# Sums first, the second embedding behind the first projections, maxima and exponentials ahead of the second projection

## The chip, the cores and the metric

One Trainium2 chip runs the same program on 8 cores, four to a die, and no core talks to another. Each core takes 2 of the 16 sequences. The metric is the device time in microseconds (us) of the slowest core, as the median of several executions. A core has a matrix engine (TensorE, PE in the rows; PEld is its weight load), a vector engine (VectorE, DVE), a scalar engine (ScalarE, ACT), GpSimd (POOL) and SyncE (SP), which here only issues transfers (DMA). Each runs its own list of instructions in order and waits on semaphores.

## The reference

Two layers on x of 16 x 256 tokens x 256 features. The first scales x by its root mean square and modulates it with an embedding of the condition, whose weights are rounded to three values and whose input is rounded to 8 bits. The second is a transformer block with 16 heads of 16 dims.

```python
# layer 0, for each sequence; c is its condition (256)
cq = round(c * 127/max|c|) / (127/max|c|)
s  = 1 / mean|w_proj|;  wq = clip(round(w_proj * s), -1, 1) / s      # 512 x 256
scale, shift = split(cq @ wq.T + b_proj)
x = x * rsqrt(mean(x*x) + 1e-6) * rms_weight * (1 + scale) + shift
# layer 1
a1 = c @ ada1_w + ada1_b                                              # shift, scale
h = layer_norm(x, ln1) * (1 + a1.scale) + a1.shift
q, k, v = heads(h @ wq + bq), heads(h @ wk + bk), heads(h @ wv + bv)
q, k = rotary(q), rotary(k)
attn = softmax(q @ k.T / 4, masked)                                   # 256 x 256, 16 heads
x = x + (attn @ v) @ wo + bo
h = layer_norm(x, ln2) * (1 + a2.scale) + a2.shift                    # a2 from c @ ada2_w
x = x + gelu(h @ w1 + b1) @ w2 + b2
```

## The kernel before

A core holds its 512 tokens as four tiles T of 128 tokens: T = 2b + t, with b the sequence (0, 1) and t the tile in it. Every engine's instructions are written out by hand in one list per engine, so the order of the code is the order of the work; semaphores alone tie the lists together. PSUM has eight banks: s1 and s2 of two each, `po`, and `mb` 0 to 2.

Matrix products of full precision are made of three fast ones: each operand is split into a rounded upper part (`_hi`) and the rest (`_lo`), and hi*hi, lo*hi and hi*lo are summed (`mm_parts`). So every weight and every activation costs a cast for its upper part and a subtraction for its lower one.

The list of work ahead of the attention groups, in stages:

- **The head.** SP loads `wp` (the projection of layer 0, 512 KB), `ident`, x of sequence 0, `condT` (the condition turned, by 2-column rows), `ada1`, `vec`, the qkv weights, x of sequence 1 and the rest, in this order. POOL issues the load of `brow`, the row of biases. ACT splits off the upper part of `brow` and sums half of |wp| (L527), DVE makes its lower part (L614, two calls for the embedding's and for q and k's half), sums the other half of |wp| (L629) and rounds the condition (L619 to L631). PE adds both sums over the partitions with `all_ones` (tile `s<-w_st`), DVE takes the mean and the bounds from it (L635 to L637) and rounds the weights in two halves (L602, L608; `w_quant`). PE multiplies them into the embeddings: `embedding(0)` for sequence 0, `embedding(1)` for sequence 1, each two halves, scale and shift. `modulation(0)` is c @ ada1_w, four column blocks of tiny products.
- **The first normalisation.** `modulate(b)` on DVE makes the gain row (L664), scales both tiles of x by the inverse root mean square and the gain (L669) and adds the shift (L674). `norm_stats`, `norm_mean` (L679 to L696), POOL's inverse root (L317) and `norm_apply` (L704) give xh; PE transposes it (L970); `affine` applies the modulation (L714) and casts and splits it (L718, L721).
- **The first projections.** `project_qk(0, t)` and `project_v(0)` on PE; `rotate` (L746, L748), `add_rotated` (L727), `lower_k` (L733) on DVE and POOL, `upper` on ACT (L491) make the split q and k of each token. PE turns them by `stack` (L1032, eight units for each sequence), ACT and DVE copy each unit out of PSUM (L498, L772).
- **Maxima.** A group G (0 to 7, four heads of one sequence) needs four `scores_for_max(G, h)` on PE (`s<-stk`) and as many `maxima(G, h)` on DVE (L780). The s1 banks hold two heads, so `scores_for_max` of a head waits until the maxima of two heads before it are done.

Then a loop over the groups: PE turns the maxima (`maxima_t`, L1080), ACT puts them beside k (L517), PE makes the scores again with the maxima inside (`scores`), ACT takes the exponentials (L512), PE mixes the values (`mix`, `po<-prob,val`), DVE normalises. The projections of sequence 1 are threaded between the first of these in pieces: `project_qk(1, t, parts)`. `modulation(1)` (c @ ada2_w) is on PE between `project_v(0)` and the first `scores_for_max`. After the groups come the output projection, the second normalisation and the feed-forward part.

`keep_warm(n)` issues n products of ones with ones of 256 columns, whose result nobody reads:

```python
WARM = {"mean": 10, "turn": 6, "affine": 3, "modulation": 2, "stacks": 5, "turn2": 6, "hidden": 5}
def keep_warm(n, dst=s2[:, 1, 1]):
    for _ in range(n):
        mm(dst, ones_r[:, 0:P], ones_r[:])
```

"P" in the text below is the moment at which PE begins `project_qk(0, 0)`, the first product with `wqkv_hi`.

## Time and profile before

| | us |
|---|---|
| median of 3 runs | 113.78 (113.73 to 114.07) |
| profiled execution, its own time | 114.74 |
| span of its slowest core (core 2), first to last instruction | 112.9 |
| spans of the eight cores | 110.9 to 112.9 |
| PE, DVE, ACT, POOL busy in the span of core 2 | 102.7, 83.4, 58.4, 45.3 |

So 1.84 us of the profiled execution lie outside the span, and it was 0.96 us longer than the median. A core's span starts with its own first instruction; what a core does at 10 us can be compared with another core's 10 us. PE counts as busy from the start of a matmul to its modelled end, so short waits inside its rows don't show as idle time; the distance from one start to the next tells more.

### The profile page before, as it was taken

What the parts mean: (1) busy time and instruction counts of PE and PEld (TensorE: products, weight loads), DVE (VectorE), ACT (ScalarE), POOL (GpSimd) and SP (SyncE); (2) the same over time, 40 slices, a digit from 0 to 9 for tenths busy, and PEclk for the clock granted to TensorE, in tenths of its full rate; (3) what the DMA queues carried; (4) which work ended last, traced back from release to release, by engine and by line L of the source; (5) the groups of instructions that cost most, each with busy time, mean ns of one, the idle gap of its engine ahead of it and who ended that gap; (6) DMA issues with size and microseconds to landing.
All of it is one profiled execution on the core that took longest, in us unless ns stands there. A gap on an engine that the chain in (4) does not pass through costs nothing.

```text
span 112.9 us, 2094 instructions; the slowest of 8 cores (110.9 to 112.9 us)
## 1 busy us (share of the span) xinstructions
PE 102.7 (91%) x749; PEld 81.9 (73%) x749; DVE 83.4 (74%) x205; ACT 58.4 (52%) x120; POOL 45.3 (40%) x68
## 2 busy tenths in 40 slices
PE   1709999979999999999999999999979999999990
PEld 1607999765899656678646666575759899999990
DVE  2793687997986887667888897979992696559711
ACT  4331580190462596375795675757696790325200
POOL 6700443741631084382991075199470055400000
DMA  3788899840000000000000000000000000020011
GB/s 82 209 223 280 197 276 304 294 176 9 0 0 0 0 0 0 3 6 0 3 0 0 6 0 0 0 6 0 0 3 0 6 0 0 0 93 6 0 46 46
DMA packets 4816, 6.42 MB, mean 57 GB/s; under 512 B 961, under 2 KB 3396, under 8 KB 4806
## 3 DMA queue, kind: packets, MB, share of 16 engines
q1 hardware_dynamic: 4768, 6.27, 18.5%
q8 instruction: 6, 0.10, 0.3%
q14 instruction: 4, 0.03, 0.1%
q0 software_dynamic: 32, 0.01, 0.1%
q10 hardware_dynamic: 6, 0.00, 0.0%
HBM read 5.76 MB, written 0.52 MB: 56 GB/s over the span
## 4 chain that ended last, share of the span: by engine, by line
PE 74%; DMA 9%; DVE 6%; issue 3%; SPq 2%; POOL 2%; ACT 1%; POOLq 0%; DVEq 0%
PE s L952 30%; PE mb L952 22%; PE po L952 10%; DMA prob<-in_wqkv 9%; PE mb L1080 4%; PE mb L1032 4%; PE s L1032 3%; DVE h_lo L721 1%; DVE aff L860 1%; POOL wqkv_lo L402 1%; DVE xh L714 1%; DVE h_hi L718 1%; POOL rstd L317 1%; PE mb L970 1%; ACT wqkv_hi L479 1%
## 5 line engine op out<-in xcount | busy, mean ns | idle before, releaser
L780 DVE TENSOR_REDUCE tok_q<-s 128x2 fp32r<-128x512 f32 x32 | 21.2, 685 | 4.1 <-PE s L952 3.9
L512 ACT ACTIVATE prob<-s 128x512 f32<-128x512 f32 x32 | 17.5, 597 | 6.7 <-PE s L952 6.4
L952 PE MATMUL s<-stk 64*128 64x256 f32 x128 | 18.8, 316 | 0.2 <-DVE tok_q L780 0.2
L952 PEld LDWEIGHTS s<-stk 64*128 64x128 f32 x128 | 12.6, 185 | 7.9 <-issue 5.0
L952 PE MATMUL mb<-w_hi,stk 128*128 128x256 f32 x64 | 12.0, 282 | 0.0
L952 PEld LDWEIGHTS mb<-w_hi,stk 128*128 128x128 f32 x64 | 10.0, 189 | 0.0
L583 ACT ACTIVATE prob<-s,vec 128x256 f32<-128x256 f32 x16 | 7.1, 470 | 5.3 <-PE s L952 5.3
L952 PE MATMUL po<-prob,val 128*32 128x256 f32 x128 | 9.8, 390 | 0.0
L952 PE MATMUL mb<-w_lo,stk 128*128 128x256 f32 x32 | 9.0, 281 | 0.0
L952 PE MATMUL s<-h_hi,w_hi 128*128 128x256 f32 x32 | 8.4, 282 | 0.0
L952 PE MATMUL s<-h_hi,w_lo 128*128 128x256 f32 x32 | 8.4, 283 | 0.0
L952 PE MATMUL s<-h_lo,w_hi 128*128 128x256 f32 x32 | 6.8, 289 | 0.6 <-DVE h_lo L721 0.6
L517 ACT CAST stk<-mb 128x512 fp32r<-128x512 f32 x8 | 4.7, 586 | 5.0 <-PE mb L1080 5.0
L952 PE MATMUL s<-ones_r 128*128 128x256 f32 x19 | 5.0, 432 | 2.5 <-POOL eps_rms L298 2.5
L952 PEld LDWEIGHTS s<-h_hi,w_hi 128*128 128x128 f32 x32 | 6.1, 190 | 0.4 <-issue 0.4
L952 PEld LDWEIGHTS s<-ones_r 128*128 128x128 f32 x19 | 4.4, 329 | 2.5 <-POOL eps_rms L298 2.5
L952 PE MATMUL mb<-ones_r 128*128 128x256 f32 x34 | 6.1, 302 | 0.0
L952 PEld LDWEIGHTS mb<-w_lo,stk 128*128 128x128 f32 x32 | 6.0, 189 | 0.0
L469 ACT ACTIVATE xh<-mb,aff 128x256 f32<-128x256 f32 x4 | 2.1, 562 | 7.5 <-PE mb L970 7.5
L952 PEld LDWEIGHTS s<-h_hi,w_lo 128*128 128x128 f32 x32 | 6.0, 187 | 0.0
L833 DVE TENSOR_TENSOR stk<-prob,stk 128x256 fp32r<-128x256 f32 x13 | 5.7, 466 | 0.3
L952 PEld LDWEIGHTS s<-h_lo,w_hi 128*128 128x128 f32 x32 | 5.0, 187 | 0.9 <-DVE h_lo L721 0.8
(186 smaller groups left out, 248.1 us busy)
## 6 DMA issues: line engine op xcount, KB each, us to landing
ada_both<-in_ada SPq DMA_DIRECT2D x2, 512.0 KB, 9.1
w_raw<-in_w SPq DMA_DIRECT2D x1, 1024.0 KB, 12.4
wp_both<-in_w SPq DMA_DIRECT2D x1, 1024.0 KB, 5.6
prob<-in_wqkv SPq DMA_DIRECT2D x1, 768.0 KB, 9.9
wp_both<-in_wproj_t SPq DMA_DIRECT2D x1, 512.0 KB, 3.8
X<-in_x SPq DMA_DIRECT2D x2, 256.0 KB, 8.4
rows<-in_rows_late SPq DMA_DIRECT2D x1, 384.0 KB, 8.4
prob<-in_wo SPq DMA_DIRECT2D x1, 256.0 KB, 7.9
```

The lines of the kernel that those rows point to most:

```text
L317: gp.tensor_tensor(rstd[:, n, c], var2[:, n, c], neg_half[:], ALU.pow).then_inc(done, 1)
L402: gp.tensor_tensor(lo, raw, hi.bitcast(F32), ALU.subtract).then_inc(wqk_lower_pool, 1)
L469: nc.scalar.activation(h_raw[:, b, k], XT_BANK[n][b][k][:, 0:SEQ], ACT.Identity, bias=aff[:, 1, c, b:b + 1], scale=aff[:, 0, c, b:b + 1]). ...
L479: nc.scalar.copy(hi, raw).then_inc(w_upper[n], 1)
L512: nc.scalar.activation(prob[:, G % 2, h], score_bank(G, h), ACT.Exp, scale=1.0 / float(np.sqrt(HD))).then_inc(exped, 1)
L517: nc.scalar.copy(stk[:, 0, 2 * gr:2 * gr + 2, seq(b)], flat(mb[0]).rearrange("p (i n) -> p i n", i=2)).then_inc(max_added, 1)
L583: nc.scalar.activation(g[:, m, seq(b)], F1_BANK[b][m // 2][:, m % 2 * SEQ:(m % 2 + 1) * SEQ], ACT.Gelu, bias=vec[:, V_F1 + m:V_F1 + m + 1] ...
L780: v.tensor_reduce(tok_q[:, b, :, head, ROW_MAX:ROW_MAX + 1], s1[:, h % 2], AX.X, ALU.max, negate=True).then_inc(maxed, 1)
L833: v.tensor_tensor(g_lo[:, m, seq(b)], g[:, m, seq(b)], g_hi[:, m, seq(b)].bitcast(F32), ALU.subtract).then_inc(g_split, 1)
L952: return nc.tensor.matmul(o, lhs, rhs, start=start, stop=stop, skip_group_check=True)
L1032: ins = nc.tensor.transpose(STK_BANK[b][u][:, i * P:(i + 1) * P], token_major(b, t, a)[:, c:c + 2].rearrange("p h e -> p (h e)").bitcast(F ...
L1080: a = nc.tensor.transpose(mb[0][:, i, t * P:(t + 1) * P], token_major(b, t, 0)[:, c:c + 2].rearrange("p h e -> p (h e)").bitcast(F32), ide ...
```

## The change

The change is one reordering of each engine's list up to the groups and in them.

- Head: `ones_r` is set first, and PE starts with 20 warm products where it had 10. The sums of |wp| come ahead of everything that concerns `brow`. The mean comes ahead of the bounds. The transfer `condT` is gone: PE transposes the condition's row and ACT copies it. Of `brow`, the embedding's half is made by DVE between the two halves of the rounded weights, and q and k's half by POOL in two instructions; POOL no longer makes the lower part of the first qkv block, which DVE does behind the cast of h.
- `embedding(0)` is cut in two halves around the first block of `modulation(0)`, and the bias is added last. `embedding(1)` goes from ahead of P to behind `project_qk(0, 1)`.
- `modulate(1)`: the scaling of the tiles of sequence 1 goes from DVE to ACT (by the root mean square) and POOL (by the gain), and the gain row, the shift and the statistics go from ahead of the rotation to behind `lower_k` and the stack copies, ahead of the first maxima.
- `norm_apply` of sequence 1 goes behind the first two maxima, `project_qk(1, 0)` and `(1, 1)` into the loop's first round, `modulation(1)` into round 6.
- ACT's eight casts of the feed-forward weights (`upper_weight("1")` and `("2")`) go into the rounds of the loop, one or two to a round.

On DVE, in the head, these rows stood between the first step of the rounded condition and the bounds before (`brow_r` is the bias row, `wp_both` the projection's weights, `cq_row` the condition, `w_st` the sums):

```order
L624 TENSOR_SCALAR cq_row<-c_row,c_st 2x256
L614 SCALAR_TENSOR_TENSOR brow_r<-brow_r,lower_row,prob 2x512 x2
L629 TENSOR_REDUCE w_st<-wp_both 128x1
L630 TENSOR_SCALAR cq_row<-cq_row 2x256
L631 TENSOR_SCALAR cq_row<-cq_row,c_st 2x256
```

And now, the same place up to the second rounded half:

```order
L628 TENSOR_SCALAR cq_row<-c_row,c_st 2x256
L630 TENSOR_REDUCE w_st<-wp_both 128x1
L631 TENSOR_SCALAR cq_row<-cq_row 2x256
L632 TENSOR_SCALAR cq_row<-cq_row,c_st 2x256
...
L617 SCALAR_TENSOR_TENSOR wq<-wp_both,w_st 128x2x256
L645 TENSOR_TENSOR cq_lo<-cq_raw,cq_hi 128x4
L648 SCALAR_TENSOR_TENSOR brow_r<-brow_r,lower_row,prob 2x512
L611 TENSOR_SCALAR wp_both<-wp_both,w_st 128x2x256
L617 SCALAR_TENSOR_TENSOR wq<-wp_both,w_st 128x2x256
```

The sum of |wp| stands behind one instruction fewer and no longer waits for the bias row; one half of that row is now between the two rounded halves.

On DVE, from `lower_k` of the first tile to the first maxima (`tok_k` is the split k, `stk` the stacked units, `tok_q<-s` the maxima), before:

```order
L733 TENSOR_TENSOR tok_k<-qk,tok_k 128x16x16
L679 COPY wait_pad<-neg_half 128x1
L692 BN_AGGR mv<-bn 128x2 x2
L696 TENSOR_SCALAR var<-mv 128x2
L772 CAST stk<-s 128x4x128 x2
L704 TENSOR_SCALAR xh<-X,mv,rstd 128x256 x2
L780 TENSOR_REDUCE tok_q<-s 128x2 x2
```

And now:

```order
L781 CAST stk<-s 128x4x128 x2
L680 TENSOR_TENSOR X<-X,mb 128x256 x2
L685 COPY wait_pad<-neg_half 128x1
L691 BN_STATS bn<-X 128x6
L685 COPY wait_pad<-neg_half 128x1
L691 BN_STATS bn<-X 128x6
L685 COPY wait_pad<-neg_half 128x1
L698 BN_AGGR mv<-bn 128x2 x2
L702 TENSOR_SCALAR var<-mv 128x2
L789 TENSOR_REDUCE tok_q<-s 128x2 x2
L710 TENSOR_SCALAR xh<-X,mv,rstd 128x256 x2
L789 TENSOR_REDUCE tok_q<-s 128x2 x4
```

The shift and the statistics of sequence 1, which stood ahead of the rotation and beside `lower_k`, now stand between the copies of the stacked units and the first maxima; `norm_apply` moved from ahead of the maxima to behind the second.

On PE, from the third scores for maxima to the first turn of the maxima (`s1` and `s2` are score banks, `mb` the others; L1032 are stacks, L1080 the maxima), before:

```order
L952 MATMUL s1<-stk 128x256 x2
L952 MATMUL mb1<-wqkv_hi,h_hi 128x512
L952 MATMUL mb1<-wqkv_lo,h_hi 128x512
L952 MATMUL mb1<-wqkv_hi,h_hi 128x512
L952 MATMUL mb1<-wqkv_lo,h_hi 128x512
L952 MATMUL s1<-stk 128x256 x2
L952 MATMUL mb1<-wqkv_hi,h_lo 128x512 x2
L952 MATMUL mb1<-brow_r,ones_r 128x512
L1032 MATMUL s2<-ident,tok_q 128x128 x4
L1032 MATMUL s2<-ident,tok_k 128x128 x4
L952 MATMUL s1<-stk 128x256 x2
L1080 MATMUL mb0<-ident,tok_q 128x128 x4
```

And now, from the first scores:

```order
L971 MATMUL s1<-stk 128x256 x4
L971 MATMUL mb0<-ones_r 128x256 x4
L971 MATMUL s1<-stk 128x256 x2
L1048 MATMUL s2<-ident,tok_q 128x128 x4
L1048 MATMUL s2<-ident,tok_k 128x128 x4
L971 MATMUL s1<-stk 128x256 x2
L971 MATMUL mb0<-ones_r 128x256 x3
L989 MATMUL mb1<-ident,xh 128x128 x2
L989 MATMUL mb2<-ident,xh 128x128 x2
...
L971 MATMUL s1<-stk 128x256 x4
L971 MATMUL mb0<-ones_r 128x256 x2
L1093 MATMUL mb0<-ident,tok_q 128x128 x4
```

The projection of sequence 1 is no longer between the scores for maxima; warm products stand there instead.

The diff, cut to what is spoken of:

```diff
-WARM = {"mean": 10, "turn": 6, "affine": 3, "modulation": 2, "stacks": 5, "turn2": 6, "hidden": 5}
+WARM = {"start": 20, "turn": 2, "affine": 5, "modulation": 1, "turn2": 6, "hidden": 5}
...
-            sp.dma_start(condT[:], cond_t.rearrange("(k p) b -> p k b", p=P)).then_inc(ld["cond"], 16)
...
+            gp.memset(ones_r[:].bitcast(F32), 1.0).then_inc(zeroed, 1)
             pool.dma_start(brow, bias_row.to_broadcast([BIAS_ROWS, 4 * D])).then_inc(ld["brow"], 16)
             gp.memset(lower_row[:], -1.0).then_inc(row_chosen, 1)
-            gp.memset(ones_r[:].bitcast(F32), 1.0).then_inc(zeroed, 1)
...
-            pool.wait_ge(w_upper["qkv"], 1)
-            raw, hi, lo = (w["qkv"][:, 0, 0:2 * D] for w in (w_raw, w_hi, w_lo))
-            gp.tensor_tensor(lo, raw, hi.bitcast(F32), ALU.subtract).then_inc(wqk_lower_pool, 1)
+            pool.wait_ge(brow_rounded, 2)
+            gp.tensor_scalar(brow_neg, brow_r[:, brow_qk].bitcast(F32), lower_row[:], None, ALU.mult).then_inc(brow_turned, 1)
+            pool.wait_ge(brow_turned, 1)
+            gp.tensor_tensor(brow_r[:, brow_qk], brow_neg, brow[:, brow_qk], ALU.add).then_inc(brow_qk_ready, 1)
             inverse_std(0, 0, mv_ready, rstd_ready)
+            inverse_rms(1)
...
-            add_rotated_q()
-            for t in range(NT):
-                lower(0, t, 0)
+            add_rotated_k()
+            lower(0, 0, 0)
+            lower(0, 1, 0)
+            pool.wait_ge(gained, 2)
+            for T in range(NT, TT):
+                pool.wait_ge(x_scaled, T - NT + 1)
+                gp.tensor_tensor(X[:, T], X[:, T], gain[:, 1], ALU.mult).then_inc(scaled, 1)
+            lower_weight("o", 0)
...
+            act.wait_ge(ld["wp"], 16)
+            nc.scalar.activation(wpq[:, 0], wp[:, 0], ACT.Abs, accum_out=w_st[:, 0:1]).then_inc(w_summed, 1)
             act.wait_ge(ld["brow"], 16)
             nc.scalar.copy(brow_r[:, brow_emb], brow[:, brow_emb]).then_inc(brow_rounded, 1)
-            nc.scalar.copy(brow_r[:, brow_qk], brow[:, brow_qk]).then_inc(brow_rounded, 1)
-            act.wait_ge(ld["wp"], 16)
-            nc.scalar.activation(wpq[:, 0], wp[:, 0], ACT.Abs, accum_out=w_st[:, 0:1]).then_inc(w_summed, 1)
+            act.wait_ge(c_turned, 1)
+            nc.scalar.copy(condT[:], s_bank[0][:, 0:KD * NB].rearrange("p (k b) -> p k b", k=KD)).then_inc(c_ready, 1)
...
+            for T in range(NT, TT):
+                act.wait_ge(rin_ready, 2)
+                nc.scalar.activation(X[:, T], X[:, T], ACT.Identity, scale=rin[:, T:T + 1]).then_inc(x_scaled, 1)
...
-            for i in range(W_QUARTERS):
-                upper_weight("2", i)
             for t in range(NT):
                 upper(0, t)
-            stack(0, range(4))
+            stack(0, range(8))
             affine(1, 0, (0, 1))
-            stack(0, range(4, 6))
-            for i in range(W_QUARTERS):
-                upper_weight("1", i)
...
+                if G < W_QUARTERS:
+                    upper_weight("1", G)
+                if NT <= G < NT + W_QUARTERS:
+                    upper_weight("2", G - NT)
...
-            dve.wait_ge(row_chosen, 2)
-            lower_bias(1, brow_emb)
-            lower_bias(2, brow_qk)
...
-            modulate(0)
+            gain_row(0)
+            apply_gain(0)
+            apply_gain(1)
+            add_shift(0)
+            add_shift(1)
             norm_stats(0, 0, x1_ready, bn_s)
             norm_mean(0, 0, bn_s, mv_s, mv_ready)
-            lower_qk()
+            lower_qk(1)
             norm_apply(0, 0, rstd_ready, xh_ready)
             modulation(0, s2[:, 0, 0, 0:2 * KD * NB])
             affine(0, 0)
             masks()
-            modulate(1)
             rotate(0, 0)
-            add_rotated(0, 1)
+            add_rotated(0, 0)
             rotate(0, 1)
             for a in range(2):
                 add_rotated(1, a)
             lower_k(0)
+            gain_row(1)
+            lower_k(1)
+            stack(0, range(4))
+            add_shift(2)
+            add_shift(3)
             norm_stats(0, 1, x1_ready, bn_s)
-            lower_k(1)
             norm_mean(0, 1, bn_s, mv_s, mv_ready)
-            stack(0, range(4))
-            norm_apply(0, 1, rstd_ready, xh_ready)
...
                 maxima(G, 0)
-                if 1 <= G <= NT:
-                    rotate(1, G - 1)
                 if pending:
                     pending[0]()
                 maxima(G, 1)
...
+                    values(0)
...
                 if G == NT:
-                    values(1)
-                stack(1, STACKED_IN.get(G, ())[:1])
+                    rotate(1, 1)
+                if G > NT + 1:
+                    stack(1, STACKED_IN.get(G, ())[:1])
                 maxima(G, 2)
                 pending = ()
                 if G >= 3:
                     turn, invert, *pending = normalise(G - 3)
-                if G == 0:
-                    values(0)
+                if G == GROUPS - 2:
+                    modulation(1, mb[2][:, 0, 0:2 * KD * NB])
+                if G == 1:
+                    rotate(1, 0)
                 maxima(G, 3)
+                if G == NT:
+                    values(1)
                 if G >= 3:
...
-                        pe.wait_ge(wqk_lower, 1)
-                        pe.wait_ge(wqk_lower_pool, 1)
-                        pe.wait_ge(brow_ready, 2)
+                        pe.wait_ge(brow_qk_ready, 1)
...
+            pe.wait_ge(zeroed, 1)
+            keep_warm(WARM["start"])
             pe.wait_ge(zeroed, 2)
-            keep_warm(WARM["mean"])
+            pe.wait_ge(w_summed_dve, 1)
+            mm(s_bank[1][:, 0:1], all_ones[:], w_st[:, 3:4], True, False)
+            pe.wait_ge(w_summed, 1)
+            mm(s_bank[1][:, 0:1], all_ones[:], w_st[:, 0:1], False, True).then_inc(wsum_done, 1)
             pe.wait_ge(ld["const"], 16)
             pe.wait_ge(c_quant, 1)
             for k in range(KD):
                 a = nc.tensor.transpose(po[:, 0, k * NB:(k + 1) * NB], cq_row[:, k * P:(k + 1) * P], ident[0:NB, 0:NB])
             a.then_inc(cq_turned, 1)
-            start_embedding(0)
-            pe.wait_ge(w_summed, 1)
-            mm(s_bank[1][:, 0:1], all_ones[:], w_st[:, 0:1], True, False)
-            pe.wait_ge(w_summed_dve, 1)
-            mm(s_bank[1][:, 0:1], all_ones[:], w_st[:, 3:4], False, True).then_inc(wsum_done, 1)
+            pe.wait_ge(ld["crow"], 16)
+            for k in range(KD):
+                a = nc.tensor.transpose(s_bank[0][:, k * NB:(k + 1) * NB], c_row[:, k * P:(k + 1) * P], ident[0:NB, 0:NB])
+            a.then_inc(c_turned, 1)
             pe.wait_ge(ld["rows"], 16)
+            pe.wait_ge(c_ready, 1)
             mm(s_bank[0][:, 0:D], all_ones[0:1, :], row).then_inc(rows_made, 1)
-            modulation(0, s2[:, 0, 0], range(KD))
-            embedding(0)
-            modulation(0, s2[:, 0, 0], range(KD, 2 * KD))
-            start_embedding(1)
-            embedding(1)
...
+            embedding(0, range(1))
+            modulation(0, s2[:, 0, 0], range(KD - 1))
+            embedding(0, range(1, 2))
+            modulation(0, s2[:, 0, 0], range(KD - 1, 2 * KD))
             keep_warm(WARM["turn"])
             pe.wait_ge(rows_ready, 1)
             transpose_in(xh, 0, XT_BANK[0][0], xh_ready, xt_done)
             keep_warm(WARM["affine"])
             project_qk(0, 0)
             project_qk(0, 1)
+            embedding(1)
             project_v(0)
-            modulation(1, mb[1][:, 0], range(KD))
-            keep_warm(WARM["stacks"], mb[2][:, 1])
+            keep_warm(4, mb[0][:, 0])
             stack(0, range(1))
-            keep_warm(WARM["stacks"], mb[2][:, 1])
+            keep_warm(4, mb[0][:, 0])
             stack(0, range(1, 2))
-            keep_warm(WARM["stacks"], mb[2][:, 1])
+            keep_warm(3, mb[0][:, 0])
             stack(0, range(2, 4))
-            modulation(1, mb[1][:, 0], range(KD, 2 * KD))
+            keep_warm(6, mb[0][:, 0])
             scores_for_max(0, 0)
             scores_for_max(0, 1)
-            transpose_in(xh, 1, XT_BANK[0][1], xh_ready, xt_done)
+            keep_warm(4, mb[0][:, 0])
             scores_for_max(0, 2)
             stack(0, range(4, 6))
             scores_for_max(0, 3)
-            project_qk(1, 0, range(KD))
+            keep_warm(3, mb[0][:, 0])
+            transpose_in(xh, 1, XT_BANK[0][1], xh_ready, xt_done)
+            stack(0, range(6, 8))
             scores_for_max(1, 0)
-            project_qk(1, 0, (KD,))
-            stack(0, range(6, 8))
             scores_for_max(1, 1)
+            keep_warm(2, mb[0][:, 0])
...
+                if G == GROUPS - 2:
+                    modulation(1, mb[2][:, 0])
                 if G == 1:
-                    project_qk(1, 1, (1,))
+                    project_qk(1, 0, range(KD))
                 if G < GROUPS:
                     scores_for_max(G, 3)
-                if G % 2:
+                if G == NT:
+                    project_v(1)
+                if G % 2 and G > NT + 1:
...
+                if NT <= G <= NT + 1:
+                    stack(1, stacks)
                 if G == 1:
+                    project_qk(1, 0, (KD,))
                     scores_for_max(G + 1, 0)
-                scores(G - 1, 0)
                 if G < GROUPS - 1 and G % 2 == 0:
```

## Rows read from the trace of the kernel before

**Rows 1.** The spans of two cores: us from first to last instruction, mean granted clock.

```profile
core 1: 112.3 us, clock 1.000
core 2: 112.9 us, clock 1.000
```

**Rows 2.** The chain that ended last, core 2: start us, us, what.

```profile
23.36 5.65 PE s L952 x14
```

**Rows 3.** Core 2, DVE: start us, us, line, operation, out<-in, count [idle before].

```profile
5.66 1.40 DVE L614 SCALAR_TENSOR_TENSOR brow_r<-brow_r,lower_row,prob 2x512 fp32r<-2x512 f32 x2 [0.71 <-ACT brow_r L524]
6.99 0.67 DVE L629 TENSOR_REDUCE w_st<-wp_both 128x1 f32<-128x512 f32 x1
...
10.34 0.16 DVE L635 TENSOR_SCALAR w_st<-s 128x1 f32<-128x1 f32 x1 [2.10 <-PE s L952]
...
14.96 1.57 DVE L669 SCALAR_TENSOR_TENSOR X<-X,rin,prob 128x256 f32<-128x256 f32 x2
16.45 0.74 DVE L674 TENSOR_TENSOR X<-X,mb 128x256 f32<-128x256 f32 x2
...
18.43 0.69 DVE L656 TENSOR_TENSOR wqkv_lo<-prob,wqkv_hi 128x512 fp32r<-128x512 f32 x1
...
36.19 0.73 DVE L704 TENSOR_SCALAR xh<-X,mv,rstd 128x256 f32<-128x256 f32 x2
37.38 1.29 DVE L780 TENSOR_REDUCE tok_q<-s 128x2 fp32r<-128x512 f32 x2 [0.46 <-PE s L952]
```

**Rows 4.** Core 2, PE: start us, us, operation, out<-in, count.

```profile
2.54 2.50 PE L952 MATMUL s<-ones_r 128*128 128x256 f32 x10 [2.54 <-POOL eps_rms L298]
...
9.29 1.01 PE L952 MATMUL s<-w_st,all_ones 128*128 128x1 f32 x4
...
16.59 0.57 PE L952 MATMUL mb<-brow_r,ones_r 2*128 2x256 f32 x1
...
19.19 1.48 PE L952 MATMUL s<-ones_r 128*128 128x256 f32 x6
...
23.36 0.77 PE L952 MATMUL s<-wqkv_hi,h_hi 128*128 128x512 f32 x1 [1.04 <-DVE h_hi L718]
...
24.35 0.63 PE L952 MATMUL s<-wqkv_hi,h_hi 128*128 128x512 f32 x1
...
27.25 0.39 PE L952 MATMUL s<-wqkv_lo,h_hi 128*128 128x512 f32 x1
...
28.94 0.39 PE L952 MATMUL po<-wqkv_hi,h_hi 128*128 128x256 f32 x1
...
30.48 0.50 PE L952 MATMUL mb<-condT,ada_both 128*128 128x2 f32 x4
...
31.53 1.09 PE L952 MATMUL mb<-ones_r 128*128 128x256 f32 x7
32.46 0.60 PE L1032 MATMUL s<-ident,tok_q 128*128 128x128 f32 x4
...
36.84 0.51 PE L952 MATMUL s<-stk 64*128 64x256 f32 x4
...
48.93 0.66 PE L1080 MATMUL mb<-ident,tok_q 128*128 128x128 f32 x4
```

**Rows 5.** Core 1, the transfer issued near 0.75 us: KB, us from issue to landing.

```profile
wp_both<-in_wproj_t SPq DMA_DIRECT2D x1, 512.0 KB, 5.4
```

**Rows 6.** Core 1, DVE, the first step behind the sums.

```profile
11.98 0.16 DVE L635 TENSOR_SCALAR w_st<-s 128x1 f32<-128x1 f32 x1 [2.10 <-PE s L952]
```

**Rows 7.** Core 1, PE, the start of the first projection.

```profile
24.31 0.47 PE L952 MATMUL s<-wqkv_hi,h_hi 128*128 128x512 f32 x1 [0.93 <-DVE h_hi L718]
```

**Rows 8.** Core 2, POOL, a subtraction beside the DVE rows of 14.96.

```profile
14.58 1.27 POOL L402 TENSOR_TENSOR wqkv_lo<-prob,wqkv_hi 128x512 fp32r<-128x512 f32 x1 [0.94 <-ACT wqkv_hi L479]
```

**Rows 9.** Core 2, ACT, four casts of feed-forward weights.

```profile
40.44 2.20 ACT L479 CAST w_hi<-wp_both 128x512 fp32r<-128x512 f32 x4
```

**Rows 10.** Core 2, a stretch: busy us (count) of PE, PEld, DVE, ACT, POOL; PEclk.

```profile
60.00:70.00 10.00, 10.00 (x96) 6.52 (x96) 8.99 (x18) 6.76 (x13) 3.60 (x4) 1.00 0.01 2
```

143 lines of the change are left out of this document (70 added, 73 removed).

## The prediction

> **What bounds the kernel now.** I read the spans of the cores first. The metric is the slowest core, and it need not be slow for the reason that the others are: core 2 has 112.9 us, core 1 has 112.3 [rows 1]. The chain of work that ended last on core 2 shows PE from 23.36 us on, nearly without a break [rows 2]; ahead of that moment, P, the chain passes through transfers, DVE and POOL. So I split the span at P: a head of 23.36 us bound by waits, and 89.5 us behind it in which PE's list sets the time.
>
> The timelines of DVE and PE show the head. DVE works on the bias row at 5.66 for 1.40 us, sums |wp| at 6.99, PE adds the sums from 9.29, and DVE has the total at 10.34 [rows 3, 4]. From there it is 13.02 us to P. Core 1 has the total only at 11.98 and P at 24.31, 12.33 us later [rows 6, 7]; its wp had taken 5.4 us to land [rows 5].
>
> Behind P core 1 needs 112.3 - 24.31 = 88.0 us, core 2 89.5. The 1.5 us are TensorE's clock: on core 2 a product of 512 columns took 0.63 us at 24.35 and 0.39 at 27.25 [rows 4], its lower and its higher level (1.2 and 2.4 GHz); core 1's very first took 0.47 [rows 7]. I read the stretches behind P at the higher level: P to the first scores for maxima 36.84 - 23.36 - 1.5 = 12.0 us, from there to the second turn of the maxima 48.93 - 36.84 = 12.1, and to the end 64.0 [rows 4].
>
> **The head.** Ten warm products took 2.50 us from 2.54 [rows 4], so twenty take 5.0. They now wait for one fill, issued ahead of the bias transfer; no row shows that start, so I take 1.7 us, between 1.2 (nothing but the fill) and 2.5 (no gain). They end at 6.7. DVE was free at 4.95 (the 0.71 us of idle time ahead of 5.66) and needs 0.67 us for its sum [rows 3], which is hidden behind the warm products. PE's addition costs 10.34 - 9.29 = 1.05 [rows 3, 4]: total at 7.7 in place of 10.34. On core 1 wp lands at 0.75 + 5.4 = 6.15, and 0.67 + 1.05 later is 7.9 in place of 11.98.
>
> From the total to P I start from core 1's 12.33, since POOL's subtraction at 14.58, beside which core 2's scaling took 1.57 us, is taken out [rows 3, 8]. Added are: the transposed condition and its copy ahead of the row product, hidden behind DVE's rounding of the first half; a half bias row (0.70) between the two rounded halves, which is on the path to the shift; two POOL instructions on q and k's bias and POOL's second root, beside DVE's scaling and `norm_apply`. Taken out is one block of `modulation(0)` ahead of the second embedding half. Two tiles of scaling took 1.57 us beside a POOL subtraction of 1.27, where the two shifts took 0.74 [rows 3, 8]; so I add 0.5, bounds -0.3 (the earlier block of modulation pays) and +1.3 (one full POOL instruction ahead). P falls at 7.7 + 12.8 = 20.5 on core 2 and 7.9 + 12.8 = 20.7 on core 1: 2.9 and 3.6 us earlier. `condT`'s transfer goes too, but x, ada1 and qkv come ahead of their users already; I count nothing, and if that cover were missing it would be a gain.
>
> The page SBUF — State Buffer of the Trainium skill (Who interferes with whom) says that DVE and GpSimd share a pair of ports as an exclusive lock for a whole instruction. The row of 14.96 agrees; taken strictly, the two POOL instructions would cost 1.3 us and not 0.5, and the sum below would end at 115.8.
>
> **From P to the first scores.** `embedding(1)` comes in behind P. Its ten products took 19.19 - 16.59 = 2.6 us at the lower level [rows 4], 1.3 at the higher. Before, they were hidden, since PE waited for h anyway (1.04 us idle ahead of 23.36 [rows 4]); so this is new on the path. `modulation(1)` goes out: two blocks and two warm products took 1.05 (30.48 to 31.53), seven warm products 0.93 (31.53 to 32.46) [rows 4], so 0.13 for a warm one and 0.39 for a block, 1.6 for four. Warm products fall from 23 to 17, -0.8. Together 12.0 + 1.3 - 1.6 - 0.8 = 10.9.
>
> **From the first scores to the second turn.** Here a wait comes in. DVE finishes the last early stack copy just as PE begins the scores. Then it has the shift and the statistics of sequence 1, which for sequence 0 took 18.43 - 16.45 = 1.98 us [rows 3], ahead of the first maxima. Before, the maxima began 0.54 us behind the first scores (37.38 [rows 3]); now it is 2.1. PE's third scores wait for the end of the first maxima, and queued behind them on PE are two stack units, the transposes of sequence 1 and everything on. That is 1.55 us; the four warm products there lie inside it. Five more warm products cost 0.65. `norm_apply` (0.73 [rows 3]), now between the second and third maxima, and the rotation ahead of the last maxima of round 1 each hold DVE while PE waits for a bank: 0.6 together, between 0 and 1.4 (0.73 and one maxima). 12.1 + 2.8 = 14.9. The ends are 13.3 (only the late first maxima count, with PE's cover of 0.4) and 16.0.
>
> **The loop.** `modulation(1)` in round 6: 1.6 us and three warm products, 2.0. PE is busy throughout there. Its four steps on DVE were in the loop before. ACT gets eight casts at 0.55 [rows 9], 4.4 us in six rounds, two each in rounds 2 and 3, where it also splits q and k; ACT was busy 6.76 of 10 us [rows 10]. A round of 4.5 us has some 1.5 free, so the fullest one overflows by about 0.5: I take 0.4, between 0 and 1.5. 64.0 + 2.4 = 66.4, from 65.5 (half the modulation lies in waits) to 67.5.
>
> **The sum.** Behind P 10.9 + 14.9 + 66.4 = 92.2 where it was 88.1: +4.1. On core 1, -3.6 + 4.1 = +0.5; on core 2, -2.9 + 4.1 = +1.2, with the same low clock behind P. Core 2 sets the time: 114.74 + 1.2 = 115.9 by the profiled execution, which was 0.96 above the median, so **115.0**.
>
> **The rivals.**
> (A) The sum as it stands, 115.0; by the bounds of its terms 113.9 to 116.2.
> (B) The clock stays low longer. Before, the higher level came on core 1 ahead of P, behind a dense run of embedding and warm products (16.59 to 20.6 on core 2 [rows 4]). That run is gone; ahead of P there are now sparse products and waits. If all eight cores enter P at the lower level and the slowest keeps it through both projections, that costs another 1.5 us, the price that core 2 paid for the first part: 116.5. Speaks for it: core 2 was low even with the dense run.
> (C) DVE and not PE sets the pace from the first maxima on, and the change is faster. DVE was busy 8.99 of 10 us in the loop [rows 10]; PE's rows hide waits on it. The first maxima come at 20.5 + 10.9 + 2.1 = 33.5 in place of 37.38, 3.9 earlier. If PE's additions behind them lie in waits for maxima, only `norm_apply` (0.73) and some 1.4 us of the modulation come back: -1.8, so 112.0. It decides when less than 2.9 us of the 4.1 remain. Against it: the first maxima's own delay is DVE work, and PE's starts in the loop are dense.
> (D) The twenty products raise the clock at once and it holds: the head's products shorten P by some 0.4, and no core pays core 2's 1.5: 113.1 to 113.9, so about 113.6. Against it: sparse work and waits of over 1 us lie between them and P.
> The page TensorE: Matmul & The Clock Gate of the Trainium skill (What's actually happening) says that activity releases a clock that is throttled by default, and that idleness gives it back; by this rule (D) could hold only while PE stays active. The trace agrees as far as core 2's level of 24.35 goes, behind 1.04 us of idle time.
>
> **How the numbers follow.** A 0.41, B 0.22, C 0.27, D 0.10. The likeliest is A. The range 112.0 to 116.8 leaves out the lower part of C (0.12) and the upper part of B (0.07). Within 0.3% (113.44 to 114.12, about what a measurement can tell) lie half of D and the edges of A and C, 0.08; faster is the rest of C and of D, 0.30; slower 0.62.
>
> **What would show it.** In the changed profile: the step on the total at 7.7 on core 2 and 7.9 on core 1; P at 20.5; ten embedding products behind the second projection in 1.3 us; DVE's shift and statistics directly ahead of the first maxima at about 33.5, and PE idle or in warm products for some 2 us there; the second turn of the maxima at P + 25.8, the end at P + 92. If the end is at P + 90 or less, C is right. If products of 512 columns take 0.63 us on all cores past P + 3.6, B is; if 0.39 at P on all, D. The prediction fails most easily by an unseen start of the head and by waits inside PE's rows.

## The result, and the profile after

| | before | after |
|---|---|---|
| median of 5 runs, us | 113.78 (113.73 to 114.21) | 127.52 (125.98 to 129.15) |
| profiled execution, its own time | 114.74 | 125.98 |
| spans of the eight cores | 110.9 to 112.9 | 117.5 to 124.2 |

The change makes the kernel slower: ratio 1.1143, 95% interval 1.1073 to 1.1213. 115.0 was predicted, with a range from 112.0 to 116.8. Medians here and below are over all executions of a kernel; ratios and their intervals are over those in which neither die ran slower than the other at a lower clock. The first view to open is that of the cores: us from first to last instruction, mean granted TensorE clock. Before, all read 1.000 [rows 1].

```profile
core 2: 122.8 us, clock 0.986
core 3: 124.2 us, clock 0.863
...
core 5: 121.2 us, clock 0.958
...
core 7: 117.5 us, clock 0.927
```

The page of the changed kernel has a line for core 3 that the page before did not need: the granted clock in 40 slices of 3.1 us, in tenths. Above it the busy share of PE.

```profile
PE   6879979999599989999699999999998999999991
...
PEclk9995558999855995589999999555899999999999
```

Four times the clock falls to half: in the head, twice between 33 and 54 us, and once far inside the loop. Some stretches of core 3, as busy us (count) of PE, PEld, DVE, ACT and POOL, then PEclk, DMA share and GB/s:

```profile
24.00:28.00 4.00, 4.00 (x32) 3.74 (x32) 2.20 (x6) 1.74 (x3) 2.84 (x5) 1.00 0.53 151
...
36.00:40.00 4.00, 4.00 (x20) 3.61 (x19) 0.69 (x1) 0.95 (x3) 0.00 (x0) 0.51 0.00 0
...
48.00:52.00 4.00, 4.00 (x16) 2.35 (x16) 1.55 (x3) 1.41 (x3) 0.22 (x1) 0.50 0.00 0
...
78.00:82.00 4.00, 4.00 (x27) 2.26 (x19) 2.60 (x6) 1.59 (x3) 1.74 (x3) 0.50 0.01 4
```

PE is busy for 4.00 of 4.00 us in the last three, and yet begins only 16 to 27 instructions, where the row at the higher level has 32. The instructions of the four rows are not the same, so the counts are a hint and not a measure; the column PEclk settles it. A busy share alone hides it.

The marks of the prediction on core 2 answer to [rows 3] and [rows 4]. DVE:

```profile
6.67 0.16 DVE L636 TENSOR_SCALAR w_st<-s 128x1 f32<-128x1 f32 x1 [0.61 <-PE s L971]
...
39.23 1.29 DVE L789 TENSOR_REDUCE tok_q<-s 128x2 fp32r<-128x512 f32 x2
```

and PE:

```profile
1.10 4.64 PE L971 MATMUL s<-ones_r 128*128 128x256 f32 x20 [1.10 <-POOL ones_r L294]
...
19.72 0.77 PE L971 MATMUL s<-wqkv_hi,h_hi 128*128 128x512 f32 x1 [0.51 <-DVE h_hi L724]
...
24.29 0.63 PE L971 MATMUL s<-wqkv_hi,h_hi 128*128 128x512 f32 x1
...
37.48 0.51 PE L971 MATMUL s<-stk 64*128 64x256 f32 x4 [0.17 <-DVE stk L781]
...
39.98 0.50 PE L971 MATMUL s<-stk 64*128 64x256 f32 x2 [1.33 <-DVE tok_q L789]
```

The total comes at 6.67 in place of 10.34 and P at 19.72 in place of 23.36: the head gains 3.6 us. But the first scores are at 37.48, 17.8 us behind P (before: 13.5), with products of 512 columns at 0.63 us as late as 24.29. The view of stretches has 1.00 for all of it on this core. That column starts at 1.00 and shows nothing before the fall at 40.8 us, although core 2 was at the lower level from its first product to about 34 us; such a core reads as full speed, and only its products' lengths tell.

### The profile page after: what moved, and what is told of

It reads as the page before. It is cut to its first block, busy times and chain, and to the rows that moved or that the text cites. A ratio compares the mean times of both kernels' runs of the same rounds, so it can differ in the third digit from the quotient of the medians.

```text
span 124.2 us, 2128 instructions; the slowest of 8 cores (117.5 to 124.2 us)
## 1 busy us (share of the span) xinstructions
PE 115.0 (93%) x765; PEld 90.1 (73%) x765; DVE 80.7 (65%) x203; ACT 59.8 (48%) x123; POOL 48.6 (39%) x71
## 4 chain that ended last, share of the span: by engine, by line
PE 76%; DMA 8%; DVE 7%; ACT 3%; issue 2%; SPq 2%; DVEq 0%
PE s L971 28%; PE mb L971 24%; PE po L971 9%; DMA prob<-in_wqkv 8%; PE s L1048 4%; PE mb L1093 4%; PE mb L1048 3%; PE mb L989 1%; ACT wqkv_hi L484 1%; DVE h_lo L729 1%; DVE tok_q L789 1%; PE s L989 1%; DVE X L680 1%; DVE rot L754 1%; DVE bn L691 1%
## 5 line engine op out<-in xcount | busy, mean ns | idle before, releaser
L971 PE MATMUL s<-stk 64*128 64x256 f32 x128 | 22.0, 353 | 3.2 <-DVE tok_q L789 1.8
L971 PEld LDWEIGHTS s<-stk 64*128 64x128 f32 x128 | 14.5, 215 | 12.6 <-issue 7.8
L971 PE MATMUL po<-prob,val 128*32 128x256 f32 x128 | 11.1, 435 | 0.0
L503 ACT CAST stk<-s 128x512 fp32r<-128x512 f32 x6 | 3.5, 587 | 10.9 <-PE s L1048 10.9
L971 PE MATMUL mb<-ones_r 128*128 128x256 f32 x40 | 8.1, 318 | 0.0
L971 PE MATMUL s<-ones_r 128*128 128x256 f32 x27 | 6.8, 432 | 1.1 <-POOL ones_r L294 1.1
L381 POOL TENSOR_TENSOR tok_q<-qk,tok_q 128x256 fp32r<-128x256 f32 x4 | 2.9, 736 | 10.2 <-ACT tok_q L496 10.2
L971 PEld LDWEIGHTS s<-ones_r 128*128 128x128 f32 x27 | 6.1, 330 | 1.1 <-POOL ones_r L294 1.1
L971 PEld LDWEIGHTS mb<-ones_r 128*128 128x128 f32 x40 | 5.8, 199 | 1.0 <-issue 0.6
L318 POOL TENSOR_TENSOR rstd<-var,neg_half 128x2 f32<-128x2 f32 x4 | 2.8, 706 | 8.6 <-DVE var L702 8.6
```

The costliest lines, as they stand in the source:

```text
L318: gp.tensor_tensor(rstd[:, n, c], var2[:, n, c], neg_half[:], ALU.pow).then_inc(done, 1)
L381: gp.tensor_tensor(split[:, :, LOWER_SLOT[a], :], src, split[:, :, 1, :].bitcast(F32), ALU.subtract).then_inc(tok_k_ready[b] if a else tok ...
L503: nc.scalar.copy(stk[:, a, 4 * h:4 * h + 4, tile(b, t)], STK_BANK[b][u].rearrange("p (i n) -> p i n", i=4)).then_inc(stk_ready["act"], 1)
L971: return nc.tensor.matmul(o, lhs, rhs, start=start, stop=stop, skip_group_check=True)
```

## The experiments

Two theories. **K, the clock**: the new order puts waits and products of two columns or two rows where dense ones stood, TensorE drops to its lower level or stays there, and that is most of the loss. **S, the schedule**: the list behind P has more work and more waits on it, at any clock. They differ in what warm products do: by K they repay their price, by S they only cost it. In the profile of the changed kernel the falls behind P are near 33 to 41 us on six cores, at 46.8 on core 3, and near 75 to 78 us on cores 3, 5 and 6; with the low stretch in the head that makes four places.

### More warm products ahead of P

```diff
-WARM = {"start": 20, "turn": 2, "affine": 5, "modulation": 1, "turn2": 6, "hidden": 5}
+WARM = {"start": 20, "turn": 6, "affine": 7, "modulation": 1, "turn2": 6, "hidden": 5}
...
+                    if n == 0:
+                        keep_warm(1)
```

> The changed kernel with eight more warm products ahead of P: one behind each block of modulation(0), six in place of two behind it, seven in place of five behind the transposes. Theory K (the clock): sparse products and waits ahead of P keep TensorE at its lower level for up to 14 us behind P (cores 2 and 4: products of 512 columns at 0.63 us until about 33). With the gaps filled every core is at its higher level by P + 4, the later falls near 33 to 44 and 75 to 85 us stay: 119 to 124 us. Theory S (the schedule: the list behind P simply has more work and waits on it): nothing is saved and eight products of 0.11 to 0.23 us are added, 127.5 to 129 us.

The added products are ten and not eight: four and two by the table, and one behind each of the four blocks. Measured: 127.46 us (126.32 to 127.77), not the 119 to 124 of K; the time alone sides with S. In the profiled execution five of the eight cores still fell in the head and returned at 18.7 to 21.4 us, earlier than the 33 to 34 us of the changed kernel's worst, but all except core 5 fell again later, core 4 three times. The slowest core decides, so mending one of four places was worth nothing in the time. The run gives something else: core 5 was at the higher level from P to the end. Its stretches,

```profile
20.00:24.00 4.00, 4.00 (x17) 2.70 (x16) 3.10 (x9) 0.45 (x2) 1.05 (x8) 1.00 0.21 70
24.00:44.00 20.00, 18.21 (x120) 14.20 (x118) 13.58 (x34) 8.23 (x16) 7.68 (x11) 1.00 0.16 53
```

its span (115.9 us) and its landmarks on PE (P, first scores, and the turns of the maxima, the first, second, third, fourth, sixth and seventh):

```profile
20.57 0.47 PE L971 MATMUL s<-wqkv_hi,h_hi 128*128 128x512 f32 x1
...
32.22 0.50 PE L971 MATMUL s<-stk 64*128 64x256 f32 x4 [0.16 <-DVE stk L781]
...
39.27 0.60 PE L1093 MATMUL mb<-ident,tok_q 128*128 128x128 f32 x4
...
47.25 0.66 PE L1093 MATMUL mb<-ident,tok_q 128*128 128x128 f32 x4
...
53.27 0.66 PE L1093 MATMUL mb<-ident,tok_q 128*128 128x128 f32 x4
...
59.84 0.66 PE L1093 MATMUL mb<-ident,tok_q 128*128 128x128 f32 x4
...
69.60 0.66 PE L1093 MATMUL mb<-ident,tok_q 128*128 128x128 f32 x4
...
76.75 0.60 PE L1093 MATMUL mb<-ident,tok_q 128*128 128x128 f32 x4
```

The same landmarks on core 1 of the kernel before, whose P is in [rows 7] and whose span in [rows 1]:

```profile
36.21 0.51 PE L952 MATMUL s<-stk 64*128 64x256 f32 x4
...
43.48 0.66 PE L1080 MATMUL mb<-ident,tok_q 128*128 128x128 f32 x4
...
48.30 0.66 PE L1080 MATMUL mb<-ident,tok_q 128*128 128x128 f32 x4
...
54.28 0.66 PE L1080 MATMUL mb<-ident,tok_q 128*128 128x128 f32 x4
...
59.12 0.66 PE L1080 MATMUL mb<-ident,tok_q 128*128 128x128 f32 x4
...
68.50 0.66 PE L1080 MATMUL mb<-ident,tok_q 128*128 128x128 f32 x4
...
73.04 0.60 PE L1080 MATMUL mb<-ident,tok_q 128*128 128x128 f32 x4
```

| stretch, both at the higher level | before, core 1 | changed list, core 5 here | difference | predicted |
|---|---|---|---|---|
| P to first scores | 11.90 | 11.65 | -0.25 | -1.1 |
| first scores to first turn | 7.27 | 7.05 | -0.22 | |
| first to second turn | 4.82 | 7.98 | +3.16 | +2.8 with the row above |
| second to third | 5.98 | 6.02 | +0.04 | |
| third to fourth | 4.84 | 6.57 | +1.73 | |
| fourth to sixth | 9.38 | 9.76 | +0.38 | |
| sixth to seventh | 4.54 | 7.15 | +2.61 | |
| seventh to the end of the span | 39.26 | 39.15 | -0.11 | +2.4 with the four above |

So S is not nothing: 95.3 us behind P in place of 88.0, +7.3, where +4.1 was predicted. And K has its size: core 3 of the changed kernel, whose list behind P is the same, took 124.2 - 18.30 (its P) = 105.9 us, 10.6 us more than these 95.3. It was at the lower level for some 26 us of them (to 19.5, 33.1 to 40, 46.8 to 54 and 77.5 to 88), where half the rate can cost at most 13.

### More warm products where PE waits for the first maxima

```diff
             scores_for_max(0, 1)
-            keep_warm(4, mb[0][:, 0])
+            keep_warm(12, mb[0][:, 0])
```

> The changed kernel with twelve in place of four warm products between the second and third scores for maxima, where PE waits 1.33 us for the first maxima. Theory K: the fall of the clock at 33 to 41 us (3.4 to 6.8 us long, on six of eight cores) goes away where that wait was its cause, which is worth half its length, 1.7 to 3.4 us, on those cores; head and round 6 unchanged: 123 to 126.5 us. Theory S: the products lie inside the wait, no change, 127 to 128 us.

Measured: 128.85 us (125.39 to 130.57). The place is mended: in the profiled execution no core falls between 33 and 44 us. Core 2:

```profile
32.00:36.00 4.00, 3.46 (x27) 2.80 (x26) 3.93 (x15) 0.00 (x0) 0.71 (x1) 1.00 0.00 0
36.00:40.00 4.00, 4.00 (x33) 3.39 (x31) 2.19 (x5) 2.50 (x6) 0.00 (x0) 1.00 0.00 0
...
74.00:78.00 4.00, 4.00 (x26) 2.06 (x26) 2.93 (x8) 1.46 (x3) 1.48 (x3) 0.52 0.02 4
78.00:82.00 4.00, 4.00 (x25) 2.96 (x25) 1.48 (x3) 1.08 (x3) 4.00 (x4) 0.50 0.00 0
```

but all eight fall near 75 us, for 7 to 10 us, four fall at 45 to 47 us, in the round that now holds both projections of sequence 1, and core 4 falls at 60. The time decides nothing: its four executions took 125.39, 127.22, 130.47 and 130.57 us, from inside the 123 to 126.5 of K to above everything expected, where the changed kernel took 125.98 to 129.15. What is shown is the place; that the other falls ate the gain is a reading.

### More warm products among the blocks of modulation(1)

```diff
-WARM = {"start": 20, "turn": 2, "affine": 5, "modulation": 1, "turn2": 6, "hidden": 5}
+WARM = {"start": 20, "turn": 2, "affine": 5, "modulation": 4, "turn2": 6, "hidden": 5}
```

> The changed kernel with four in place of one warm product behind each of three blocks of modulation(1) in round 6. Theory K: that stretch of 2-column products is what let the clock fall at 75 to 85 us on cores 3, 5 and 6 (10.2 us at half the rate, 5 us); with more columns among them no core falls there, at a price of 9 x 0.11 = 1.0 us on all: the slowest core is then one that was late in the head, 124 to 126.5 us, and no core shows 0.5 between 70 and 100 us. Theory S: 1.0 us more, 128 to 129 us.

Measured: 126.59 us (125.07 to 127.12), at the upper edge of K's 124 to 126.5. As K said, no core falls in or behind round 6 any more; seven of the eight have at least one of the two earlier falls. The nine warm products cost 1.1 us (8.23 us in place of 7.15 between the sixth and seventh turn), and the median is 0.9 us below that of the changed kernel, which these spreads cannot tell from nothing.

### The three together

> All three at once. Theory K: nearly the whole loss is the clock; what is left is the lengthened list behind P (core 7 of the changed kernel needed 95.4 us from P to the end of its last product with 6.0 us of it at the lower level, so about 92.4 without): 115 to 118 us, granted clock 1.00 from 30 us to the end on all cores. Theory S: 129 to 131 us.

Measured: 121.55 us (121.17 to 121.70), ratio to the kernel before 1.0678 (1.0642 to 1.0715). Three fillings that each moved the median by -0.9 to +1.3 take 6.0 us off the changed kernel's together, though they add 27 products (the highest of the four times is 4.3 us below the changed kernel's lowest): that is K, and rules out S as the only cause. Expected were 115 to 118; two cores still fell behind P, at 45 and at 58 us, in rounds whose order none of the fillings touched.

### Only modulation(1) moved, on the kernel before

```diff
-            modulation(1, mb[1][:, 0], range(KD))
...
-            modulation(1, mb[1][:, 0], range(KD, 2 * KD))
...
+                if G == GROUPS - 2:
+                    modulation(1, mb[2][:, 0])
```

> The kernel before with only modulation(1) moved: from behind project_v(0) and the stacks to round 6, on PE and DVE, with one warm product behind each of three blocks. Theory K: 1.6 to 2.4 us go ahead of the first scores, 2.6 us come in round 6 (7.15 in place of 4.53 us between two turns of the maxima, as in the changed kernel), and that stretch lets the clock fall for 7 to 10 us on some core in nearly every execution, 3.4 to 5 us more: 117 to 120 us. Theory S (no role of the clock): 114 to 115 us, granted clock 1.00 throughout.

The warm products behind its blocks go from two behind each of four to one behind each of three, as in the change. Measured: 120.02 us (119.50 to 121.29), beside 114.07 for the kernel before. One edit of the change is enough for 6 us. Core 0 in round 6, and PE's rows there:

```profile
64.00:68.00 4.00, 4.00 (x37) 2.39 (x38) 3.52 (x7) 2.91 (x6) 3.06 (x3) 1.00 0.00 0
...
72.00:76.00 4.00, 4.00 (x23) 2.34 (x19) 2.18 (x6) 1.09 (x2) 1.92 (x3) 0.50 0.00 0
```

```profile
68.27 0.61 PE L954 MATMUL mb<-condT,ada_both 128*128 128x2 f32 x4
...
70.06 0.59 PE L954 MATMUL mb<-condT,ada_both 128*128 128x2 f32 x4
70.58 0.79 PE L954 MATMUL s<-stk 64*128 64x256 f32 x2
```

Two scores of 256 columns take 0.79 us from 70.58, at the lower level; ahead of them stand sixteen products of two columns. Six of eight cores fell there, for 7 to 11 us. Core 5 did not fall and has a span of 113.4, with 7.15 us between its sixth and seventh turn, as in the table: the move costs 2.6 us in the loop at the higher level. Ahead of the first scores it gives back only 11.90 - 11.31 = 0.6 us (core 0: P at 23.44, first scores at 34.75), though four blocks and eight warm products went, 2.6 us by their rows: in this list they had stood beside work of DVE and POOL, and PE now waits 0.85 us for POOL's lower half of q (at 30.58) and 0.88 us for DVE's stack copy (at 34.75).

### The head alone, on the kernel before

```diff
-            below_minus_half(1)
             dve.wait_ge(cq_upper, 1)
             v.tensor_tensor(cq_lo[:], cq_raw[:], cq_hi[:].bitcast(F32), ALU.subtract).then_inc(cq_lower, 1)
+            dve.wait_ge(row_chosen, 2)
+            lower_bias(1, brow_emb)
+            below_minus_half(1)
             ternary(1)
...
+            keep_warm(WARM["mean"])
+            pe.wait_ge(zeroed, 2)
+            pe.wait_ge(w_summed_dve, 1)
+            mm(s_bank[1][:, 0:1], all_ones[:], w_st[:, 3:4], True, False)
+            pe.wait_ge(w_summed, 1)
+            mm(s_bank[1][:, 0:1], all_ones[:], w_st[:, 0:1], False, True).then_inc(wsum_done, 1)
...
-            keep_warm(WARM["affine"])
+            embedding(1)
             project_qk(0, 0)
```

> The kernel before with the head of the change alone: ones_r first, twenty warm products, the sums of |wp| ahead of the bias row, the embedding's half of it between the two rounded halves, q and k's half on DVE between scaling and shift, embedding(0) in two halves around a block of modulation(0); embedding(1) stays ahead of P, between the transposes and P, in place of the three warm products there. The condT transfer, POOL's and ACT's part and everything behind P are as before. Theory K: P falls at 20.0 to 20.6 us (23.0 to 24.3 before), the ten dense products of embedding(1) bring the clock up within 4 us behind P as before, it stays up, and behind P the 85.4 us to the last product are unchanged: 110 to 111 us. Rival: the earlier head itself is what loses the clock, and all cores run at the lower level well behind P or lose it again: 114 to 119 us.

Measured: 117.34 us (116.08 to 118.54), in the rival's band. P came at 20.0 to 22.5, four cores had the higher level back by about 20 us and the best reached a span of 107.9, but core 7 had 114.3:

```profile
16.00:20.00 4.00, 3.62 (x15) 2.91 (x15) 3.21 (x8) 1.21 (x3) 2.62 (x4) 0.50 0.91 282
20.00:24.00 4.00, 4.00 (x11) 2.83 (x11) 2.95 (x10) 1.47 (x4) 1.50 (x8) 0.50 0.51 136
24.00:28.00 4.00, 4.00 (x9) 2.20 (x8) 1.71 (x3) 1.17 (x3) 0.96 (x1) 0.50 0.49 194
...
32.00:36.00 4.00, 4.00 (x34) 4.00 (x35) 1.20 (x6) 0.59 (x1) 0.70 (x1) 0.96 0.00 0
```

Its PE had no idle time from 17.43 us on and stayed at the lower level to 32.3. What stood in that stretch were, among dense products, the bias products of two rows:

```profile
19.30 0.58 PE L953 MATMUL mb<-brow_r,ones_r 2*128 2x256 f32 x1
...
20.96 0.58 PE L953 MATMUL po<-brow_r,ones_r 2*128 2x256 f32 x1
...
24.32 0.79 PE L953 MATMUL s<-brow_r,ones_r 2*128 2x512 f32 x1
```

### The two bias products of embedding(1) moved out of the dense run

This is the kernel of the section above, with one more edit; `embedding(1)` itself no longer makes its bias products.

```diff
+            for half in range(2):
+                bias(1, half, True, False)
             keep_warm(WARM["turn"])
             pe.wait_ge(rows_ready, 1)
             transpose_in(xh, 0, XT_BANK[0][0], xh_ready, xt_done)
             embedding(1)
```

> b1_head_alone (median 117.34) with the two 2-row bias products of embedding(1) moved ahead of the warm products, so that from the warm products to the bias product that ends project_qk(0, 0) PE has products of 128 rows and 128 to 512 columns only. On core 7 of b1_head_alone the granted clock stayed at 0.5 from 8.44 to 32.33 us although PE had no idle time behind 17.43 us; it came back in project_v(0), the first long run without 2-row products. Theory K2 (products of few rows or columns count little for the clock, as idle time does): every core is at the higher level by 24.5 us, P at 20.5 to 21.2, spans 107.5 to 109.5, 109.8 to 111.3 us. Rival (once a core has lost the early high clock it is held low whatever it does): 116 to 118.5 us, cores low until 29 to 33 us as in b1_head_alone.

Measured: 111.18 us (110.68 to 111.77), ratio to the kernel before 0.9738 (0.9706 to 0.9771): faster than before and after, and inside the expected band. P at 19.7 to 20.5; all eight cores at the higher level by 21.6 us, and none loses it again. The core that entered P at the lower level the longest:

```profile
20.48 0.63 PE L953 MATMUL s<-wqkv_hi,h_hi 128*128 128x512 f32 x1
...
21.34 0.54 PE L953 MATMUL s<-wqkv_hi,h_hi 128*128 128x512 f32 x1
21.71 0.40 PE L953 MATMUL s<-wqkv_lo,h_hi 128*128 128x512 f32 x1
```

The same products as in the head alone, in another order, and 6.2 us less; the slowest time here is 4.3 us below the fastest there. The two kernels ran on different chips, on which the kernel before took 114.07 and 114.08 us. In the five executions no core has a span above 110.0 us, where those of the head alone go up to 116.8. Some 0.7 us are the products' own: on core 7 of the head alone the ten took 3.30 us (18.16 to 21.46), here on core 4 the two took 0.72 (from 15.75) and the eight 1.85 (18.63 to 20.48). The rest goes with the clock.

### Are the twenty early warm products to blame?

In the changed kernel and in the head alone many cores rise near 5 us, fall at 8 to 10, and only then stay low. Two runs: the head alone with ten early products, and the kernel before with twenty.

```diff
-WARM = {"mean": 20, "turn": 6, "affine": 0, "modulation": 2, "stacks": 5, "turn2": 6, "hidden": 5}
+WARM = {"mean": 10, "turn": 6, "affine": 0, "modulation": 2, "stacks": 5, "turn2": 6, "hidden": 5}
```

> b1_head_alone with ten in place of twenty warm products at the start. Rival to K2: the twenty raise the clock near 5 us, and the fall that follows near 8 us is what holds a core low. Then ten, which raised no core before 20 us in the kernel before, give 110 to 111.5 us. Theory K2: the early rise and fall are harmless by themselves; the 2-row products between the transposes and the end of the projections decide, and some cores still stay low until 28 to 33 us: 115 to 118.5 us.

Measured: 117.95 us (114.62 to 118.06), on the same chip as the 111.18 above. The lowest is a little under the 115 to 118.5 of K2, and all are far above the 110 to 111.5 of the rival. With no early rise, core 5 was still low to 28.8 us.

```diff
-WARM = {"mean": 10, "turn": 6, "affine": 3, "modulation": 2, "stacks": 5, "turn2": 6, "hidden": 5}
+WARM = {"mean": 20, "turn": 6, "affine": 3, "modulation": 2, "stacks": 5, "turn2": 6, "hidden": 5}
...
+            gp.memset(ones_r[:].bitcast(F32), 1.0).then_inc(zeroed, 1)
             pool.dma_start(brow, bias_row.to_broadcast([BIAS_ROWS, 4 * D])).then_inc(ld["brow"], 16)
```

> The kernel before with ones_r set first and twenty in place of ten warm products, nothing else. By the rival, cores that rise near 5 us fall near 8 us and stay low to 25 to 33 us: 116 us or more. Theory K2: cores fall too but come back at 20 to 24.5 us, as before, by the dense run of embedding(1), warm products and transposes; the sums are not earlier since they stand behind the bias row: 113 to 114.3 us.

Measured: 115.61 us (113.61 to 124.75), ratio to the kernel before 1.0002 (0.9971 to 1.0033). Six of eight cores rose and fell early and all were back by 24.7 us. The theory that the early rise holds a core down falls with both runs. One thing stays open: five of the ten executions took 117.0 to 124.8 us, where four of fifteen of the kernel before took 115.7 to 118.4; whether the twenty products have a part in that, no run tells.

### embedding(1) ahead of P in the changed kernel

```diff
-            keep_warm(WARM["affine"])
+            embedding(1)
             project_qk(0, 0)
             project_qk(0, 1)
-            embedding(1)
```

> The changed kernel with embedding(1) back ahead of P, between the transposes and P, in place of the five warm products. Theory K: P stays at 18.3 to 20.3, from P to the first scores 1.3 us less at the higher level, and the dense ten products shorten the low stretch behind P, so that all cores are at the higher level by P + 5; the falls near 33 to 44 and 75 to 85 us stay: 121 to 125 us. Theory S: 1.3 us less than the changed kernel, 126 us.

Measured: 127.71 us, from 122.17 to 137.38: inconclusive. P moved to 19.8 to 21.5, and in the profiled execution seven cores had spans of 114.1 to 116.1 against 120.4 of core 1, which was low to 31.5 us. Its bias products stood in the run ahead of P too. In the slowest execution one core had a span of 135.6. The trace prices embedding(1), though. Core 5 is at the higher level from its second projection on,

```profile
22.75 0.50 PE L971 MATMUL s<-wqkv_hi,h_hi 128*128 128x512 f32 x1
...
30.39 0.51 PE L971 MATMUL s<-stk 64*128 64x256 f32 x4 [0.16 <-DVE stk L781]
```

and needs 7.64 us from there to the first scores. With embedding(1) in between, core 5 of the run with more warm products ahead of P needs 32.22 - 22.64 = 9.58.

### Two waits of the schedule

ACT's casts of q and k behind the exponentials, on the kernel with the three fillings:

```diff
-                if 1 <= G <= NT:
-                    upper(1, G - 1)
                 if G:
                     exp(G - 1, 2)
                     exp(G - 1, 3)
+                if 1 <= G <= NT:
+                    upper(1, G - 1)
```

> The changed kernel with the three fillings of a4_all_three (median 121.55) and ACT's casts of q and k of sequence 1 behind the exponentials of the round before instead of ahead of them. Theory: in round 3 PE waits 1.04 us for those exponentials while ACT makes two casts of 0.62 us; with them first, the round from third to fourth turn falls from 6.56 us at the higher level to 5.4 to 5.8 and the time to 120 to 121 us. Rival: the casts feed POOL and the stack units that PE needs in the same round, so the wait only moves there: 6.4 to 6.8 us and 121.5 us.

Measured: 125.25 us (122.61 to 125.35), where 120 to 121 or 121.5 were expected; every execution is above the 121.70 that was the highest of the kernel with three fillings, by 0.9 us at the least. On core 6, at the higher level, the third round went from 6.57 to 7.27 us, since PE waited behind it for POOL's lower half of q:

```profile
57.20 0.66 PE L1048 MATMUL mb<-ident,tok_q 128*128 128x128 f32 x4 [1.25 <-POOL tok_q L381]
```

In the kernel with fillings PE waited 1.04 us at this place for ACT's exponentials; that wait is gone and another stands behind it. So I read the cause as the whole chain from the projection over ACT and POOL to the stacks, which the change starts a round later, and not as ACT's order; no run starts the projection earlier. The cast of weights in this round had no part in it: ACT was idle for 0.44 us behind it.

The first maxima ahead of the shift and the statistics (with the fillings of the head and of round 6):

```diff
-            add_shift(2)
-            add_shift(3)
-            norm_stats(0, 1, x1_ready, bn_s)
-            norm_mean(0, 1, bn_s, mv_s, mv_ready)
...
                 maxima(G, 1)
+                if G == 0:
+                    add_shift(2)
+                    add_shift(3)
+                    norm_stats(0, 1, x1_ready, bn_s)
+                    norm_mean(0, 1, bn_s, mv_s, mv_ready)
```

> a4_all_three (median 121.55) with DVE's two first maxima ahead of the shift and the statistics of sequence 1, norm_apply behind the third maxima, and the twelve warm products there back at four. The step of the prediction: the first maxima come 1.2 us late and everything queued on PE behind them waits. By it the first maxima begin 0.5 us behind the first scores (1.75 in the changed kernel), PE's idle time of 1.33 us ahead of the third scores goes, and on a core at the higher level the first scores to the first turn of the maxima take 5.8 to 6.4 us in place of 7.02. Rival: the transposes of sequence 1 wait for the same DVE work later, and that distance stays at 6.8 to 7.3 us. The time hangs on where the clock falls, 119 to 122 us either way.

`norm_apply` also goes behind the third maxima, and the warm products between the scores are four again. Measured: 123.16 us (122.28 to 127.06), above the expected 119 to 122. The wait for the maxima is gone and stands three rows on, at the transposes (core 3, clock 1.000):

```profile
32.12 0.51 PE L971 MATMUL s<-stk 64*128 64x256 f32 x4 [0.16 <-DVE stk L781]
...
33.38 0.50 PE L971 MATMUL s<-stk 64*128 64x256 f32 x2
...
37.51 0.66 PE L989 MATMUL mb<-ident,xh 128*128 128x128 f32 x4 [1.64 <-DVE xh L710]
```

First scores to first turn took 7.63 us in place of 7.05. The rival (6.8 to 7.3) was right that nothing is gained, and even its band was too low.

## Why the prediction was wrong

**The head: right, and the gain a little larger.** Predicted: total at 7.7 and 7.9 on cores 2 and 1, P at 20.5 and 20.7. Measured: 6.67 and 7.14, 19.72 and 19.90. The warm products begin at 1.10, not at 1.7, and the order within the head behaves as reckoned.

**The assumption that the clock, once up, stays up: wrong, and the step that failed.** "I read the stretches behind P at the higher level" was true of the kernel before and was carried over to a list from which its conditions had been taken. The dense run ahead of P was gone, waits and 2-row or 2-column products stood in new places, and the clock fell on all eight cores behind P, on core 3 three times. Price on that core 10.6 us, by the difference of two cores with the same list. The whole sum for core 3 against core 2 before: -5.1 for P (18.30 for 23.36), +7.3 for the list, +10.6 for the clock, -1.5 for core 2's own low stretch, together the 11.3 us between 112.9 and 124.2.

Rival B named the mechanism and the missing dense run, but priced it with the one low stretch that the trace showed, 1.5 us through part of the projections. On core 2 the lower level lasted to 34 us. And it looked only around P. Where the change moved modulation(1) into round 6, the text said "PE is busy throughout there" and stopped; the single-edit run shows that the busy PE there, on products of two columns, lost the clock on six cores. The 0.8 us that fewer warm products save ahead of the first scores were counted as a pure gain, as if they did nothing for the clock.

On this rule the Trainium skill, page TensorE: Matmul & The Clock Gate, section What's actually happening, says that the throttled state is the default and activity releases it. The trace of the changed kernel agrees as far as a start at the lower level goes (0.23 us for a warm product from 1.10 us on), but a busy share of 4.00 in 4.00 us was not enough to bring the level back: core 7 of the head alone had no idle time from 17.43 us on and was at the lower level to 32.3. The row of 24.35 that the prediction gave for idleness does not bear on it: core 2 was at the lower level ahead of the 1.04 us of idle time too (six warm products in 1.48 us at 19.19 [rows 4], where seven took 0.93 at the higher level).

**P to the first scores: -1.1 predicted, -0.25 measured.** The term that was mis-sized is embedding(1). Without it the changed list needs 7.64 us from the second projection to the first scores, with it 9.58: 1.94 in place of 1.3, all of it on the path. Core 3 of the changed kernel has the same 1.94 (22.83 to 24.77). The 2.6 us of before, of which the prediction took half, had both bias products side by side ahead of the other eight; now each stands alone behind its half, and at the lower level the ten take 3.32 us (26.85 to 30.17 on core 2). The going of modulation(1) and of six warm products, priced at 2.4, was about right: the kernel before needs 9.91 us for this stretch on core 1 (26.30 to 36.21), the changed list without embedding(1) 7.64. That the single-edit run gave only 0.6 for nearly the same products does not speak against it: there DVE's statistics of sequence 1 still stood ahead of its stack copies, and PE waited 1.7 us for POOL and DVE in the stretch.

**First scores to second turn: +2.8 predicted, +2.94 measured, for the wrong reason.** The first maxima did come 1.75 us behind the scores and PE did wait 1.33 us, but up to the first turn nothing was lost (-0.22), since the projection of sequence 1 had left that stretch. The loss is the round behind it, +3.16, which now holds both projections. Taking the late maxima away did not help. The sum agreed by luck; the terms did not.

**The loop: +2.4 predicted, +4.65 measured.** modulation(1) cost 2.61 in place of 2.0. Of the casts on ACT, priced at 0.4, no cost is seen in the third round, where ACT was idle for 0.44 us behind one; no run takes them out. The largest term that the sum did not have is the +1.73 of the third round, where the later projection reaches ACT, POOL and the stacks one behind another.

**Rivals C and D.** C (faster) asked for less than 2.9 us of added list; there were 7.3. D asked for a clock that the twenty early products raise and that holds; where they raised it, at 5 to 6 us, it was lost by 9.6.

**What stays open.** Which rounds lose the clock in the kernel with three fillings is known (from 45 and 58 us on), but no run took those places apart. The +3.16 of the round with the projections and the +1.73 of the third round were not undone by runs of their own. That products of two rows or columns are what cost the clock is shown for one place, ahead of P; in round 6 the run moved all of modulation(1), its warm products too. What decides which core loses it is not known.

## What to carry to other kernels

An order of work for TensorE has two prices, its length and the clock that it leaves behind; when an edit takes dense products away, or puts tiny ones or waits between dense ones, reckon with every stretch behind it at half rate, on the slowest of all cores, and look at the instruction count beside the busy share to see it. Judge such places together: here, with four of them, mending one changed nothing measurable, mending three gave 6 us, and an order with none (the early sums of this change, with the dense run ahead of P kept and its 2-row products moved out) was 2.6% faster than the kernel before. A step that stands beside other engines' work costs little where it stands and its full length where it is moved to: moving modulation(1) alone gave back 0.6 us and cost 2.6, ahead of any loss of the clock.

## What the hardware showed that was not expected

- The clock falls in the middle of an apparently full PE: at 70 us in the single-edit run, behind sixteen 2-column products with three 256-column products among them, and it took 7 to 11 us of a busy PE to return.
- Eight cores with the same list lose it differently. In one execution of that run cores 5 and 7 kept the higher level through round 6 and six did not; the slowest core's time is then a draw. The changed kernel spread by 2.5% where the kernel before beside it spread by 0.4%, though in later sets single executions of the kernel before lost the clock too (120.56 us, with one core at a mean of 0.943).
- Moving two products of two rows, 0.58 us each, out of a dense run was worth 6.2 us of kernel time, of which about 0.7 is their own length.
- The granted clock reads 1.00 for a core that has been at the lower level from its start (core 2 of the changed kernel, 0.63 us for 512 columns at 24.29, 0.39 in [rows 4] at the higher level).
